# Each core finishes only its own 128 tokens: down products of all experts ahead of the choice, and the products of zeros set in other places

## The diff under test

The 4 cores of a batch row still compute the row up to the choice. What follows it is done for 128 tokens only, which each core picks with a mask `own` (a new input, 1 for its block of the 4 and 0 for the rest); the result of a core is 128 x 128.

- POOL multiplies `X[b]` and `xnT[b]` by the mask and sums the four blocks, to `x_own` and `xT_own`; the bias of the base product is added to `x_own` alone. `add_bias(3, ...)` and POOL's part in the up weight go.
- PE multiplies `xT_own` by the down weights of all 8 experts, two experts to a product of 128 rows (`own_down`, 4 products), and by the base weight (`own_base`), between `gram(1)` and `losses()`. ACT adds the bias and cuts at zero (`middle`, 4 operations).
- After the choice, `chosen` has 5 columns: for each of the 4 pairs a column that is 1 on the 64 rows of the chosen expert, and one column for the up bias. DVE scales two of the four middle tiles by it, ACT the two others (`pick_middle`), and `own_up` adds 5 products (one for the up bias) to the base product. DVE adds 128 x 128 to `x_own`; one DMA of 64 KB stores it.
- `choose_down`, `choose_up`, `adapter_down`, `adapter_up`, `base` and the input `w_up` go; `pack_e` carries the up weights.
- `keep_warm` stands in 26 places of the list with 58 products; before, 68 products stood in 26 places. 6 stand between `losses()` and `own_up()`, where 11 and 1 stood.

```diff
@@ sync @@
-            for b in HALVES:
-                sp.wait_ge(x_new[b], 6)
-                sp.dma_start(out[T * b:T * (b + 1)].rearrange("(c p) e -> p c e", p=P), X[b][:, :, :]).then_inc(stored, 16)
-            sp.wait_ge(stored, 16 * NB)
+            sp.wait_ge(last_done, 1)
+            sp.dma_start(out, x_own[:, :]).then_inc(stored, 16)
+            sp.wait_ge(stored, 16)
@@ gpsimd @@
-            add_bias(3, LN_F1)
-            pool.wait_ge(biased[NB - 1], 4)
-            pool.wait_ge(w_up_in, 16)
-            pool.wait_ge(picked, CHOSEN)
-            pool.tensor_tensor(w_up_t[:, 0:P // 2, :], w_up[:, 0:P // 2, :],
...
+            def own_tokens(b):
+                pool.wait_ge(x_new[b], ADDED[LN_F1])
+                pool.tensor_tensor(own_parts[b][:, :, :], X[b][:, :, :],
+                                   own[:, NC * b:NC * (b + 1)].unsqueeze(2).broadcast_to([P, NC, P]), ALU.mult
+                                   ).then_inc(own_parted[b], 1)
+            def own_features(b):
+                pool.wait_ge(xnT_done[b], X_LN[LN_F1])
+                pool.tensor_tensor(ownT_parts[b][:, :, :], xnT[b][:, NOW].rearrange("p (c t) -> p c t", c=NC),
...
+            def sum_own(parts, target, done, least):
+                for b in HALVES:
+                    pool.wait_ge(own_parted[b], least)
+                pool.tensor_tensor(parts[0][:, :, :], parts[0][:, :, :], parts[1][:, :, :], ALU.add).then_inc(done, 1)
+                pool.wait_ge(done, 1)
+                pool.tensor_tensor(target[:, :], parts[0][:, 0, :], parts[0][:, 1, :], ALU.add).then_inc(done, 1)
...
+            own_tokens(0)
+            own_features(0)
+            own_tokens(1)
+            own_features(1)
+            sum_own(ownT_parts, xT_own, own_xT, 2)
+            sum_own(own_parts, x_own, own_x, 1)
+            pool.wait_ge(own_x, 2)
+            pool.tensor_tensor(x_own[:, :], x_own[:, :], rows[:, 3, :], ALU.add).then_inc(own_x, 1)
@@ scalar @@
+            def middle():
+                act.wait_ge(down_ps, 1)
+                for j in range(NPE):
+                    act.activation(mid[:, j, :], bank[1][2][:, tok(j)], ACT.Relu, bias=w("e", "b_down")[:, j:j + 1]
+                                   ).then_inc(mid_done, 1)
+            def pick_middle():
+                act.wait_ge(mid_done, NPE)
+                act.wait_ge(picked, CHOSEN)
+                for j in (2, 3):
+                    act.activation(mid_s[:, j, :], mid[:, j, :], ACT.Copy, scale=chosen[:, j:j + 1]
+                                   ).then_inc(mid_picked_act, 1)
@@ vector @@
-            choose_down()
-            choose_up()
-            add_experts(0)
-            add_experts(1)
+            def pick_middle():
+                dve.wait_ge(mid_done, NPE)
+                dve.wait_ge(picked, CHOSEN)
+                for j in (0, 1):
+                    dve.tensor_scalar(mid_s[:, j, :], mid[:, j, :], chosen[:, j:j + 1], None, ALU.mult
+                                      ).then_inc(mid_picked, 1)
+            def add_own():
+                dve.wait_ge(own_x, 3)
+                dve.wait_ge(last_ps, 1)
+                dve.tensor_tensor(x_own[:, :], x_own[:, :], bank[0][3][:, 0:P], ALU.add).then_inc(last_done, 1)
@@ tensor @@
+            def own_down():
+                pe.wait_ge(own_xT, 2)
+                for j in range(NPE):
+                    mm = pe.matmul(bank[1][2][:, tok(j)], w("e", "w_down")[:, tok(j)], xT_own[:, :], start=True, stop=True)
+                mm.then_inc(down_ps, 1)
+            def own_base():
+                pe.wait_ge(own_xT, 2)
+                pe.matmul(bank[0][3][:, 0:P], xT_own[:, :], w("e", "w_base"), start=True, stop=False, skip_group_check=True)
+            def own_up():
+                pe.wait_ge(small_in, SMALL)
+                pe.wait_ge(picked, CHOSEN)
+                pe.matmul(bank[0][3][:, 0:P], chosen[0:NE, NPE:NPE + 1].broadcast_to([NE, P]), b_up[:, :],
+                          start=False, stop=False, skip_group_check=True)
+                for j in range(NPE):
...
+                    mm = pe.matmul(bank[0][3][:, 0:P], mid_s[:, j, :], w("e", "w_up")[:, tok(j)], start=False, stop=True,
+                                   skip_group_check=True)
+                mm.then_inc(last_ps, 1)
...
-            keep_warm(bank[0][0], 11)
-            base(0)
-            adapter_down(0)
-            adapter_down(1)
-            keep_warm(bank[0][0], 1)
-            base(1)
-            adapter_up(0)
-            adapter_up(1)
+            own_down()
+            own_base()
             losses()
+            keep_warm(bank[0][0], 6)
+            own_up()
```

More of the change, by code:

```diff
@@ L54 @@
 NE, EH, ER = 8, 32, 64
+NPE = NE // 2
+NPICK = NPE + 1
 GR = 2 * P + 1
@@ L130, in decoder_kernel @@
         b_enc = sb("b_enc", [1, NE * EH])
-        b_downT = sb("b_downT", [ER, NE])
+        b_up = sb("b_up", [NE, P])
+        own = sb("own", [P, NB * NC])
         conn_i = sb("conn_i", [P, NE], I32)
@@ L134, in decoder_kernel @@
         conn_wrap = sb("conn_wrap", [P, NE])
-        routes = sb("routes", [P, NE, NE])
+        routes = sb("routes", [P, NPICK, NE])
         mask_u8 = sb("mask_u8", [1, S2], U8)
@@ L562, in encode @@
                                    ).then_inc(enc_done[b], 1)
-            def middle(b):
-                act.wait_ge(down_ps[b], 1)
-                act.wait_ge(picked, DOWN_B)
-                act.activation(mid[b][0:ER, :], bank[b][1][0:ER, 0:T], ACT.Relu, bias=b_down_s[:, :]
-                               ).then_inc(mid_done[b], 1)
+            def middle():
[9 more added lines that the diff above has]
+                                   ).then_inc(mid_picked_act, 1)
             log_exp_tables()
@@ L693, in _ @@
             encode(1)
-            middle(0)
-            middle(1)
+            middle()
+            pick_middle()
         @block.vector
@@ L1474, in encoders @@
                 mm.then_inc(enc_ps[b], 1)
-            def base(b):
-                for c in range(NC):
-                    pe.matmul(bank[b][3][:, tok(c)], xnT[b][:, WIN + P * c:WIN + P * (c + 1)], w("e", "w_base"),
-                              start=(c == 0), stop=False, skip_group_check=True)
+            def own_down():
[6 more added lines that the diff above has]
+                pe.matmul(bank[0][3][:, 0:P], xT_own[:, :], w("e", "w_base"), start=True, stop=False, skip_group_check=True)
             def gram(b):
@@ L1751, in constants @@
     dd = dict(causal=(chunk[:, None] <= np.arange(CH)[None, :]).astype(f32), head_block=head_rows(HD))
-    e = dict(number=np.tile(np.arange(NE, dtype=f32), (P, 1)), falling=np.tile(np.arange(NE, 0, -1, dtype=f32), (P, 1)),
+    pair = 2 * np.arange(NPE, dtype=f32)[None, :] + (rows[:, None] >= ER)
+    e = dict(number=np.concatenate([pair, rows[:, None]], 1).astype(f32), falling=np.tile(np.arange(NE, 0, -1, dtype=f32), (P, 1)),
              same_expert=head_rows(EH), of_expert=(rows[:, None] // EH == np.arange(NE // 2)[None, :]).astype(f32))
@@ L1819 @@
         row = core * NROW // NCORES
-        own = dict(x=given["x"][row], ctxT=np.tile(given["ctx_1024"][row].T, (1, NR)), mask=given["mask_BxS2_bf0"][row][None])
+        own = dict(x=given["x"][row], ctxT=np.tile(given["ctx_1024"][row].T, (1, NR)), mask=given["mask_BxS2_bf0"][row][None],
+                   own=np.tile(np.arange(NB * NC) == core % (NB * NC), (P, 1)).astype(np.float32))
         maps.append(shared | {f"in_{k}": np.ascontiguousarray(v) for k, v in own.items()})
@@ L1823 @@
     d = {k[3:]: nc.dram_tensor(k, a.shape, mybir.dt.from_np(a.dtype), kind="ExternalInput").ap() for k, a in maps[0].items()}
-    out = nc.dram_tensor("out", (S, P), F32, kind="ExternalOutput").ap()
+    out = nc.dram_tensor("out", (P, P), F32, kind="ExternalOutput").ap()
     decoder_kernel(nc, d, out)
     results = run_bass_kernel_spmd(nc, maps, core_ids=list(range(NCORES))).results
-    return np.stack([results[NCORES // NROW * row]["out"] for row in range(NROW)])
+    return np.concatenate([results[core]["out"] for core in range(NCORES)]).reshape(NROW, S, P)
```

143 lines of the change are left out of this document (58 added, 85 removed).

## The computation

```python
def _L1_ffn_ref(x, W_base, b_base, W_enc, b_enc, W_dec, b_dec, W_down, b_down, W_up, b_up, connected_idx):
    base = jnp.einsum('btd,de->bte', x, W_base) + b_base
    h = jax.nn.relu(jnp.einsum('btd,ndh->nbth', x, W_enc) + b_enc[:, None, None, :])
    recon = jnp.einsum('nbth,nhd->nbtd', h, W_dec) + b_dec[:, None, None, :]
    losses = jnp.mean((recon - x[None]) ** 2, axis=(2, 3))      # expert, batch row
    top1 = jnp.argmin(losses, axis=0)
    adp = connected_idx[top1]                                   # one expert for each batch row
    Wd, bd = (W_down[adp], b_down[adp])
    Wu, bu = (W_up[adp], b_up[adp])
    mid = jax.nn.relu(jnp.einsum('btd,bdr->btr', x, Wd) + bd[:, None, :])
    adapter_out = jnp.einsum('btr,brd->btd', mid, Wu) + bu[:, None, :]
    return base + adapter_out
```

## Where the time went without the edit

| what | value |
|---|---|
| device time, median of 3 runs | 148.33 us (148.08 to 148.43) |
| the profiled execution, its own time | 148.28 us |
| its span, first to last instruction, slowest core | 146.5 us |
| spans of the 8 cores | 144.8 to 146.5 us |
| PE busy | 131.3 us (90%), 1362 products |
| DVE busy | 92.3 us (63%) |
| ACT busy | 77.9 us (53%) |
| POOL busy | 19.5 us (13%) |
| products of zeros (L1133) | 82, 23.9 us busy, 405 ns mean |

### Its profile

How to read it: one execution, slowest core, us unless ns; L and a number is a source line. 1 busy time by engine, 2 the same in 40 slices (tenths; PEclk the granted TensorE clock), 3 DMA queues, 4 the chain that set the end, 5 groups by cost and what they waited for, 6 DMA issues and landing times.

```text
span 146.5 us, 3373 instructions; the slowest of 8 cores (144.8 to 146.5 us)
## 1 busy us (share of the span) xinstructions
PE 131.3 (90%) x1362; PEld 89.2 (61%) x1362; DVE 92.3 (63%) x266; ACT 77.9 (53%) x177; POOL 19.5 (13%) x51
## 2 busy tenths in 40 slices
PE   6689999989889999999898989998979999998872
PEld 2257775947665756779676647785637656476541
DVE  1507989393895965546685866547996815430882
ACT  3235428259617878888757770115429788441020
POOL 8400000001005100101000553001010000110210
PEclk9999999999999999999999999999999999999997
DMA  3899994000000000000000000000000000000002
GB/s 73 199 307 296 150 358 131 4 0 4 2 0 4 0 0 0 4 0 0 0 0 0 4 2 4 4 0 4 0 0 0 0 4 0 0 0 0 4 4 72
DMA packets 2738, 6.00 MB, mean 41 GB/s; under 512 B 464, under 2 KB 1633, under 8 KB 2594
## 3 DMA queue, kind: packets, MB, share of 16 engines
q1 hardware_dynamic: 2722, 5.78, 14.5%
HBM read 5.52 MB, written 0.26 MB: 39 GB/s over the span
## 4 chain that ended last, share of the span: by engine, by line
PE 67%; DVE 12%; ACT 11%; DMA 4%; issue 3%; SPq 1%; DVEq 0%; ACTq 0%
PE bank L1150 11%; PE bank L1322 5%; PE bank L1133 5%; DMA pack_a<-in_pack_a 4%; PE bank L1343 4%; PE bank L1145 3%; PE bank L1331 3%; PE bank L1300 3%; PE bank L1434 3%; PE bank L1490 3%; PE bank L1213 3%; PE bank L1154 2%; ACT oT_raw L514 2%; DVE shift L848 2%; ACT L408 2%
## 5 line engine op out<-in xcount | busy, mean ns | idle before, releaser
L1133 PE MATMUL bank<-zeros 128*128 128x512 bf16 x82 | 23.9, 405 | 1.3 <-POOL zeros L331 1.3
L360 POOL TENSOR_TENSOR X<-X,rows 128x256 f32<-128x256 f32 x8 | 5.8, 725 | 93.0 <-DVE xn L724 74.7
L418 ACT ACTIVATE lnv<-mv,eps 128x2 f32<-128x2 f32 x14 | 4.1, 296 | 19.8 <-DVE mv L719 19.8
L1133 PEld LDWEIGHTS bank<-zeros 128*128 128x128 bf16 x82 | 8.1, 107 | 9.1 <-issue 3.0
L848 DVE TENSOR_REDUCE shift<-bank 128x4 f32<-128x308 f32 x32 | 12.9, 469 | 1.1 <-PE bank L1300 1.0
L729 DVE TENSOR_TENSOR X<-X,bank 128x256 f32<-128x256 f32 x12 | 5.0, 420 | 9.0 <-PE bank L1154 6.8
L1322 PE MATMUL bank<-q_stack,k_stack 100*103 100x256 f32 (+1 forms) x48 | 10.4, 318 | 0.0
L839 DVE SCALAR_TENSOR_TENSOR q_stack<-bank,pack_b,q_stack 32x256 fp32r<-32x256 f32 x16 | 7.1, 476 | 4.5 <-ACT q_stack L489 4.5
L1322 PEld LDWEIGHTS bank<-q_stack,k_stack 100*103 100x103 f32 (+1 forms) x48 | 6.6, 168 | 3.9 <-ACT probs L502 1.7
L1150 PE MATMUL bank<-xnT_row,pack_b 128*128 128x256 f32 x32 | 7.9, 388 | 1.2 <-ACT xnT_row L431 0.9
L724 DVE TENSOR_SCALAR xn<-X,mv,rstd 128x128 f32<-128x128 f32 x20 | 6.1, 345 | 4.0 <-ACT rstd L421 3.9
(11 more groups left out here) (202 smaller groups left out, 274.5 us busy)
## 6 DMA issues: line engine op xcount, KB each, us to landing
pack_b<-in_pack_b SPq DMA_DIRECT2D x1, 1272.5 KB, 12.2
pack_e<-in_pack_e SPq DMA_DIRECT2D x1, 782.0 KB, 14.6
pack_a<-in_pack_a SPq DMA_DIRECT2D x1, 709.5 KB, 7.9
pack_c<-in_pack_c SPq DMA_DIRECT2D x1, 514.0 KB, 11.7
pack_d<-in_pack_d SPq DMA_DIRECT2D x1, 481.0 KB, 12.3
pack_a<-in_pack_a SPq DMA_DIRECT2D x1, 400.0 KB, 6.3
pack_m<-in_pack_m SPq DMA_DIRECT2D x1, 328.0 KB, 8.3
w_up<-in_w_up SPq DMA_DIRECT2D x1, 260.0 KB
```

The source lines that it names most:

```text
L1133: pe.matmul(target[:, :], zeros[:, 0:P], zeros[:, :], start=True, stop=True)
```

## Timing with the edit

The edit saved 2.5% of the run time.

The changed kernel takes 144.57 us in the median (144.23 to 144.75), the kernel before 148.26 beside it (148.08 to 148.43): a ratio of 0.9748, with an interval from 0.9726 to 0.9771, so 3.7 us or 2.5% faster. The forecast was 144.2, with a range of 143.3 to 145.5. In some executions, of the kernel before too, some cores show a lower granted clock for long, 0.81 from about 80 us on in the traces; that part of those cores is left out of what follows, and such executions out of the comparisons.

The account below looks back on a forecast made before the run. PE's order was taken to bound the kernel up to `gram(1)`, mostly DVE's work on weights the end. End 3.87, store 0.10 and middle 0.10 make 4.07 us off 148.28: 144.2, eight times in ten 143.3 to 145.5.

Parts of the forecast that it names:

- Ahead of the choice: Between `gram(1)` and `chosen`: ten records cost 1.2 us, a 0.55 wait goes, losses end 0.40 later (0.2 to 0.8).
- POOL: Mask products and sums ahead of the down products: `xT_own` at 133.1 or 133.9, PE asks at 135.19; cost nothing.
- The shared port: Last normalisation of half 1 on DVE: held by one POOL operation, at most 0.73 us; cost 0 to 0.25, taken as 0.
- Behind the choice: From `chosen` to the last sum: 1.9 us instead of 6.18; last sum at 140.27 instead of 144.14, 3.87 less (3.2 to 4.3).
- The store: From the last sum to the end of the span: 2.26 us instead of 2.36 (2.0 to 2.4), one store with half the bytes.
- The middle: Moved products of zeros between the start and `gram(1)`: 0.1 us less in sum, bounds 0.6 less and 0.4 more.
- POOL as the bound: Rival at the choice: late `xT_own` makes the losses later, 1.5 to 2.8 us lost, time about 146; chance 0.11.
- The clock: Rival ahead of the transposed maxima: five zeros instead of eight, clock falls for 4.8 us of PE work, 149.0; chance 0.04.
- The dearer places: Rival on added or moved zeros: each of 8 called hidden costs half of 0.215, 0.9 us more, 145.1; chance 0.09.
- An end that does not shorten: Rival at the end: DVE was not what ended it, the chain runs through the stores; time 148, chance 0.01.

## Looking back

### Why the prediction was right, and where it was not

**Ahead of the choice.** Right in mechanism: the ten records start as `gram(1)` ends, without idle, and the wait of 0.55 for `loss_gram` is gone. Mis-sized: the losses start 1.11 later and not 1.20 (the two base records alone measured 0.22, so 0.11 each, my lower bound), and end 0.28 later instead of 0.40.

**POOL.** I gave `xT_own` until 133.1 without holds by DVE and 133.9 with them, a cover of 2.1 or 1.3 us ahead of PE at 135.19. It came at 132.48 with PE at 134.72: 2.2 us. DVE did not hold POOL up: the sums took 0.72 and 0.45 beside its loss terms, and 0.72 and 0.46 later without them. POOL's cost was nothing, as forecast.

**The shared port.** The mechanism of the cost term missed, without consequence. I had the last normalisation held by a POOL operation. Timeline of the changed kernel, core 6:

```profile
127.56 0.61 POOL L395 TENSOR_TENSOR own_parts<-X,own 128x256 f32<-128x256 f32 x1
127.90 0.62 DVE L755 TENSOR_SCALAR hx<-X,mv,rstd 128x128 f32<-128x128 f32 x2 [0.60 <-ACT rstd L444]
...
130.47 0.61 POOL L401 TENSOR_TENSOR ownT_parts<-xnT_row,own 128x256 f32<-128x256 f32 x1 [2.30 <-ACT xnT_row L451]
130.63 0.48 DVE L967 TENSOR_TENSOR x_sum<-x_sum 128x1 f32<-128x1 f32 x1 [2.11 <-ACT xnT_row L451]
...
131.23 0.72 POOL L409 TENSOR_TENSOR ownT_parts<-ownT_parts 128x256 f32<-128x256 f32 x1
131.41 0.57 DVE L971 SCALAR_TENSOR_TENSOR loss_bias<-loss_bias,xsq,b_sq 128x8 f32<-128x8 f32 x1
```

The normalisation ran through while POOL worked, 0.62 for two against 0.60; the one-column sum ended with POOL's operation, 0.48 instead of 0.16 before, and so did the third loss term, 0.57 instead of 0.23, and the fourth. So some operations of DVE are held and some aren't. The Trainium skill (SBUF — State Buffer, "SBUF: two separate sides") ties the lock to DVE operations in a two-port mode or with two SBUF inputs; I had used the rule without that condition. The row of the sum agrees with it, and of the normalisation's mode no row says anything.

One such hold lay in the kernel before, on the path, and my reading of its end took it for work. Its timeline behind the choice:

```profile
138.13 1.68 POOL L396 TENSOR_TENSOR win_exp<-w_up,chosen 65x512 f32<-65x512 f32 x1 [8.36 <-DVE chosen L988]
...
138.60 1.22 DVE L994 TENSOR_TENSOR b_down_t<-b_downT,chosen 64x8 f32<-64x8 f32 x1
```

DVE's product of 64 x 8 ended with POOL's (139.82 and 139.81). A step of 128 x 8 that nobody held took 0.23, so I estimate that 1.0 of the 6.18 us was this hold. The change took it away with the weights, and no run tells the two apart.

**Behind the choice.** Mis-sized: 2.08 instead of 1.91. The order of events is the forecast's: PE done with the zeros as `chosen` comes, scaled tiles in time, no wait ahead of the up products. The terms left out are the hand-overs: 0.11 us from the last product to the sum where I had 0.04, and 0.52 from `chosen` to the first up record where I had 0.45.

**The store.** Mis-sized: 1.98 instead of 2.26, just past my lower bound of 2.0. The 64 KB land 1.55 us from the issue; the second 128 KB before took 1.92, and I had kept nearly all of that. The late landing on one core in some executions, 1.1 us or more, was in no term.

**The middle.** This is the step that failed: 0.10 us of gain forecast, 0.16 of loss measured, inside the bounds and of the wrong sign. Taken by place, as read from the starts of DVE's instructions: two zeros fewer behind the first projection, +0.15 forecast and 0.10 at once and nothing two microseconds later; the zero ahead of the sums, 0.2 and 0.21 lost; the two at 83.89, 0.2 and 0.15 gained; the third zero in the linear values, 0.1 and 0.18 lost; ahead of the first masks, 0.05 and 0.22 gained; and between the window transposes, which I had put among those where the next product waits for another engine, 0.15 lost. Runs undid three of these places: the zero ahead of the sums and the one in the linear values (0.39 together, as read), and two of the four between the window transposes (0.20). The rest is a reading. The error is one of method: I asked at each place whether the next instruction waited in the trace of before, and did not ask whether it would still wait when the place ahead of it had gained.

**The rivals.** POOL as the bound: not so, with 2.2 us to spare. The clock: it held, but the place was well chosen, since five products fewer make it fall there; its price is 1.3 to 1.6 us and not 4.8, as it fell for 3.4 us, which at half the clock can cost 1.7 at most, where I had doubled 4.8 us of work. The argument against it, that 1.84 us of idle at the start had left the clock up, was weak: the same place shows falls behind 1.89 us and none behind 2.79. The dearer places: yes in sign, but 0.26 over my term instead of 0.9. An end that does not shorten: no.

### What to carry to other kernels

Move work that needs no decision ahead of the decision, even where it delays the decision: 0.28 us in front bought 1.16 behind, and the choice among eight experts' weights, 4.4 us on DVE from `chosen` to the up weight (137.96 to 142.34), went altogether. Read each stretch between two instructions that all cores share; tenths of a microsecond show there that whole executions hide. Where filler work holds the clock, count it as work: take it out one place at a time, and look at the granted clock of that place, as one place alone decided 1.3 us or more here.

### What the runs showed of the hardware that was not expected

- Where a 16 KB instruction load started 0.55 to 1.33 us behind a last store's issue, one sixteenth of the store's packets started only at its end, and the store landed 1.1 to 1.8 us late (7 of 88 stores). It struck the core that set the profiled time.
- Two stores of 64 partitions took 0.92 us more than one of 128, each half landing later than the whole.
- A product of POOL with a mask broadcast along the tokens (0.61 us) was quicker than an addition of two full operands of the same size (0.72).
- Longer idle does not always mean a fall of PE's clock: 2.79 us ahead of the first transposition left it up once, and 1.97 us between the products of the first cross attention brought it down on all eight cores.
